# GpSimd copies the index columns of its own gathers, one column beside each gather, in place of ScalarE's copies

## The chip, the core and the metric

The kernel runs on one core of one Trainium2 chip. A time is the device time of one execution in microseconds (us). The engines are called as the profile calls them: PE is TensorE's matmul, PEld its weight load, DVE is VectorE, ACT is ScalarE, POOL is GpSimd, SP is SyncE, the queue that issues plain DMAs. GpSimd issues the indirect DMAs, the gathers by index, and the profile counts the time that an indirect DMA takes on GpSimd as busy time of that engine.

## What is computed

The reference is a graph network of two layers over 6250 nodes of 128 numbers and 206,250 edges that stand sorted by their destination (`src`, `dst`). Cut to what matters:

```
# layer 0
msg = edge_weight[:, None] * x[src]
agg = segment_sum(msg, dst)
x = layernorm(x + (relu((x + agg) @ W1 + b1) @ W2 + b2))
# layer 1, three hops; agg = x at first, rel = edge_emb[edge_type]
h, t = agg[src], agg[dst]
att = sum((h @ q_w) * tanh((rel * t) @ k_w), axis=1)
w = softmax of att over the edges of one src
agg = segment_sum(w[:, None] * rel * t, src) / count
agg = agg / norm(agg)
out = out + agg + x
# at the end
x = layernorm(x + out)
```

`x[src]` and `agg[dst]` are the gathers that this case is about: 128 rows of 512 bytes each, fetched by 128 row numbers.

## The kernel before

The edges are put into slots: 1664 tiles of 128 edges, four tiles to a group (`GROUP`), so 416 groups (`z.slot_groups`). Four stages run over these groups one after the other: layer 0 (`vector_l0`, `scalar_l0`, `tensor_l0`) and three hops (`vector_hop`, `scalar_hop`, `tensor_hop`; `hop` 0, 1, 2; the first one also fetches the types of the edges and keeps what it makes of them for the other two). Between the stages, and ahead of the first, stand short stretches that sort, build tables or work on nodes; each stage is a block of its own, and an engine enters it after a barrier of all engines.

Each engine has its own written-out order, and semaphores tie the engines together. There is no scheduler: an engine does its instructions in the order in which the code writes them.

In every stage `pool_rows` is all that GpSimd runs, apart from a few short DMAs behind layer 0. For each group it issues four indirect DMAs, one per tile (line 683). A DMA reads one column of `idx`, 128 row numbers, one in each partition, and brings 128 rows of `of` (the input `x` in layer 0, `node_rows` in the hops) into slot g of `rows`, a ring of eight groups (`RING`). The first eight groups are written out, then a loop of 51 turns issues eight groups a turn.

`idx` is a ring of four places of eight columns, each for two groups (`BATCH`). ScalarE fills it: `first_idx` (line 713) fills the whole ring at the start of a stage with four copies, and `scalar_idx` (line 719) copies eight columns of `others`, the table of all row numbers of the stage, whenever two groups are done. Ahead of the gathers of a group GpSimd waits for three things: that the product made from the old rows of this slot is done (`s_free`: `s_rt` in layer 0, `s_made` in the hops), that the columns are copied (`s_copy_idx`, every second group), and that the engines have come to the group `behind` before this one (`s_step`: `s_acc`, 5 groups, in layer 0; `s_rtt`, 4 groups, in the hops). The counts that it waits for stand in registers, which it adds to once a group.

Who needs the rows: ScalarE in layer 0 (line 1487, `weighed` from `rows`), VectorE in the hops (line 1886, `rt` from `tails`). In a hop the chain goes on from `rt` to TensorE (line 1973, transposes), ScalarE (line 2014), TensorE (line 1967), ScalarE (line 2009), TensorE (line 1952), VectorE (lines 1893 and 1902), ScalarE (line 2031) and so on, each some groups behind the one before it.

Of the kernel before, what the change touches and what calls it, by code (L numbers as in the profile page):

```python
# [7 lines left out]
ACT = mybir.ActivationFunctionType  # L8
# [3 lines left out]
I32 = mybir.dt.int32  # L12
# [3 lines left out]
P = 128  # L16
BANK = 512
GROUP = BANK // P
UNROLL = 4
AHEAD = 2  # L20
RING = 8
TURN = 8
BATCH = 2
WIDE = P + 1
HOPS = 3
LN_EPS = 1e-5
# [99 lines left out]
def done(lag, per=1):  # L126
    return lambda i: per * (i - lag + 1) if i >= lag else 0
# [101 lines left out]
def gnn_two_layers(nc, x, src, dst, edge_type, edge_weight, w1, b1, w2, b2, edge_emb, q_w, k_w, out):  # L229
    z = Sizes(x.shape[0], src.shape[0], x.shape[1], edge_emb.shape[0])  # L230
    assert z.D == P and z.T * 2 == P and z.groups % UNROLL == 0
    top = ExitStack()
    with top:
# [3 lines left out]
        def tensor(ctx, name, shape, dt=F32):  # L237
            return ctx.enter_context(nc.sbuf_tensor(name, shape, dt))
# [8 lines left out]
        node_rows = dram("node_rows", (z.NP, z.D))  # L247
# [422 lines left out]
        sp_tail = [sem(f"sp_tail{i}") for i in range(RING)]  # L670
        s_copy_idx, s_taken, s_acc, s_rt = sem("s_copy_idx"), sem("s_taken"), sem("s_acc"), sem("s_rt")
# [3 lines left out]
        def stretch(a):  # L675
            return slice(a, min(a + BANK, z.slot_tiles))

        def pool_rows(e, name, rows, idx, of, s_free, s_step, behind):

            def gather(g):  # L680
                b, first = g // BATCH, g % BATCH * GROUP
                for t in range(GROUP):
                    e.indirect_dma_start(out=rows[:, g, t, :], out_offset=None, in_=of,  # L683
                                         in_offset=bass.IndirectOffsetOnAxis(ap=idx[:, b, first + t:first + t + 1], axis=0)).then_inc(sp_tail[g].h, 16)

            for g in range(RING):
                if g % BATCH == 0:
                    e.wait_ge(s_copy_idx.h, s_copy_idx.at(g // BATCH + 1))
                if g > behind:
                    e.wait_ge(s_step.h, s_step.at(g - behind))  # L690
                gather(g)
            freed, copied, stepped = (e.alloc_register(f"{n}_{name}") for n in ("freed", "copied", "stepped"))
            e.reg_mov(freed, s_free.at(1))
            e.reg_mov(copied, s_copy_idx.at(RING // BATCH + 1))
            e.reg_mov(stepped, s_step.at(RING - behind))
            with e.Fori(0, z.slot_groups // RING - 1):
                for g in range(RING):
                    e.wait_ge(s_free.h, s_free.at(1))
                    e.wait_ge(s_free.h, freed)
                    if g % BATCH == 0:  # L700
                        e.wait_ge(s_copy_idx.h, copied)
                    e.wait_ge(s_step.h, stepped)
                    gather(g)
                    e.reg_add(freed, freed, 1)
                    e.reg_add(stepped, stepped, 1)
                    if g % BATCH == 0:
                        e.reg_add(copied, copied, 1)
            for r in (freed, copied, stepped):
                e.free_register(r)

        def first_idx(e, others, idx):
            for b in range(RING // BATCH):
                e.activation(idx[:, b, :], others[:, b * BATCH * GROUP:(b + 1) * BATCH * GROUP], ACT.Copy).then_inc(s_copy_idx.h, 1)

        def scalar_idx(s, others, idx, s_free, lag=0):

            if s.i > lag and s.live(lag) and (s.i - lag) % BATCH == 0:
                s.wait_ge((s_free, done(lag + 1)))
                s.e.activation(idx[:, ((s.i - lag) // BATCH - 1) % (RING // BATCH), :],
                               others[:, bass.ds(s.at(lambda i: GROUP * (i - lag + RING - BATCH)), BATCH * GROUP)], ACT.Copy)\  # L720
                    .then_inc(s_copy_idx.h, 1)

        def load_sections(s, e_type, at_section, most, lag, first=0, count=GROUP):
            _, values = nc.values_load_multi_w_load_instructions(
# [19 lines left out]
        with ExitStack() as ctx:  # L744
# [102 lines left out]
                                      start=False, stop=True, skip_group_check=True)  # L847
                    mm.then_inc(s_summed.h, 1)

            others = tensor(ctx, "l0_others", [P, z.slot_tiles + (RING - BATCH) * GROUP], I32)  # L850
            weights = tensor(ctx, "l0_weights", [P, z.slot_tiles])
            low_of = tensor(ctx, "l0_low_of", [P, z.slot_tiles])
            at_wide = tensor(ctx, "l0_at_wide", [1, z.slot_tiles], I32)
# [309 lines left out]
            fetch, put = tensor(ctx, "runs_fetch", [P, K], I32), tensor(ctx, "runs_put", [P, K], I32)  # L1163
            run_words = tensor(ctx, "run_words", [P, RUNS, SPREAD], I32)
            inner = ExitStack()
            idx = tensor(inner, "l0_idx", [P, RING // BATCH, BATCH * GROUP], I32)
            rows = tensor(inner, "l0_rows", [P, RING, GROUP, z.D])
            weighed = tensor(inner, "l0_weighed", [P, 2, GROUP, z.D])
            hot = tensor(inner, "l0_hot", [P, 2, GROUP, P])
# [311 lines left out]
            def scalar_l0(s):  # L1481
                e = s.e
                if s.live(1):
                    g2, g4 = s.slot(1, 2), s.slot(1, RING)
                    s.wait_ge((sp_tail[g4], ring_count(1, RING, 16 * GROUP)), (s_acc, done(3)))
                    for t in range(GROUP):
                        last = e.activation(weighed[:, g2, t, :], rows[:, g4, t, :], ACT.Copy,  # L1487
                                            scale=weights[:, bass.ds(s.at(lambda i, t=t: GROUP * (i - 1) + t), 1)])
                    last.then_inc(s_rt.h, 1)
                scalar_idx(s, others, idx, s_rt)  # L1490
                scalar_laid(s)
                scalar_column(s)

# [14 lines left out]
            with nc.Block() as block:  # L1508
                @block.sync
                def _(e):  # L1510
                    sync_sort(e)

                @block.gpsimd
                def _(e):
                    pool_rows(e, "l0", rows, idx, x, s_rt, s_acc, 5)
                    pool_runs(e)

                @block.scalar
                def _(e):
                    first_idx(e, others, idx)  # L1520
                    phases(e, "ga", scalar_l0, z.slot_groups, steps, (TURN, 16 * GROUP, 5), TURN)

                @block.vector
                def _(e):
                    e.memset(counts[:, :], 0.0)
                    e.memset(head_counts[:, :], 0.0)
                    e.tensor_copy(from_psum, column[:, :]).then_inc(s_column.h, 1)
                    e.wait_ge(s_column.h, 2)
                    phases(e, "gv", vector_l0, z.slot_groups, steps, (TURN, GROUP * TURN, 5), TURN)
                    e.wait_ge(s_taken.h, z.slot_tiles)  # L1530

                @block.tensor
                def _(e):
                    phases(e, "gt", tensor_l0, z.slot_groups, steps, (TURN, GROUP * TURN), TURN)
            inner.close()
            s_copy_idx.base += (z.slot_groups + RING) // BATCH - 1
            for s in (s_rt, s_acc):
                s.base += z.slot_groups
            s_taken.base += z.slot_tiles
# [88 lines left out]
                s.base += node_groups  # L1628


        others = tensor(top, "tails_of_slots", [P, z.slot_tiles + (RING - BATCH) * GROUP], I32)
        parted = tensor(top, "parted", [P, z.slot_tiles])
        at_column = tensor(top, "at_column", [1, z.slot_tiles], I32)
        at_wide = tensor(top, "at_wide", [1, z.slot_tiles], I32)
# [147 lines left out]
        s_made, s_sums = sem("s_made"), sem("s_sums")  # L1782
        s_added_in = [sem(f"s_added_in{t}") for t in range(GROUP)]
        s_oht, s_rel, s_rtt, s_rts = sem("s_oht"), sem("s_rel"), sem("s_rtt"), sem("s_rts")
# [16 lines left out]
        for hop in range(HOPS):  # L1801
            with ExitStack() as ctx:
                qt = tensor(ctx, f"qt{hop}", [P, z.NP])
                idx = tensor(ctx, f"idx{hop}", [P, RING // BATCH, BATCH * GROUP], I32)
                tails = tensor(ctx, f"tails{hop}", [P, RING, GROUP, z.D])
                first = hop == 0
                rows_in = tensor(ctx, f"rows_in{hop}", [P, UNROLL, GROUP, 2, P], BF16) if first else None
# [230 lines left out]
                        s.e.activation(fade[:, g8, :], fall[:, g8, :], ACT.Exp).then_inc(s_fade.h, 1)  # L2038

                def scalar_hop(s):  # L2040
                    scalar_idx(s, others, idx, s_made, 2)
                    if first:
                        tanh(s, 3)
                        fading(s, 5)
                        copy_products(s, 2)
                        copy_relations(s, 1)
                        exponents(s, 4)
                        copy_weights(s, 5)
                    else:
                        copy_relations(s, 0)  # L2050
                        tanh(s, 4)
                        fading(s, 7)
                        copy_weights(s, 7)
                        exponents(s, 5)
                        copy_products(s, 2)
# [86 lines left out]
                with nc.Block() as block:  # L2142
# [12 lines left out]

                    @block.gpsimd
                    def _(e):
                        pool_rows(e, f"hop{hop}", tails, idx, node_rows, s_made, s_rtt, 4)

                    @block.vector  # L2160
                    def _(e):
# [8 lines left out]

                    @block.scalar
                    def _(e):
                        first_idx(e, others, idx)
                        scalar_q(e)
                        marked_pipeline(e, f"ha{hop}", scalar_hop, z.slot_groups, deep + 2, base, () if first else (pair_in,))
                        scalar_nodes(e)
                s_copy_idx.base += (z.slot_groups + RING) // BATCH - 1
                for s in (s_oht, s_rel, s_copied) if first else (s_copied,):
                    s.base += z.slot_groups
                for s in (s_made, s_rtt, s_rts, s_kw, s_th, s_att, s_min, s_low, s_exp, s_et, s_ets, s_sums, s_stepped, s_fall, s_fade, *s_added_in):  # L2180
# [56 lines left out]
```

## Time and profile before

| | us |
|---|---|
| median of three executions | 8858.4 (8858.12 to 8860.58) |
| the profiled execution | 8870.15 |
| its span, from the first instruction to the last | 8868.3 |
| GpSimd busy | 6411.4 (72% of the span) |
| TensorE matmul busy | 7143.3 (81%) |
| VectorE busy | 6547.1 (74%) |
| ScalarE busy | 6067.6 (68%) |

All times of rows are of the profiled execution. Layer 0's gathers run from about 170 to 2275 us, those of the hops from about 2439 to 4525, 4577 to 6655 and 6709 to 8786 us. The busy shares are means over stages that are not alike, so they don't tell what bounds a stage. The idle time before a group of instructions is listed with what ended it; "issue" means that the engine waited for nothing that the profile shows. Register operations, branches and waits of an engine's sequencer don't count as busy.

### The profile page before, as it was taken

To read this page: it belongs to the slowest core of one execution; us is meant where nothing else is said; L and a number is where in the kernel's file an instruction comes from. 1 tells how busy PE (TensorE), PEld (TensorE's weight loads), DVE (VectorE), ACT (ScalarE), POOL (GpSimd) and SP (SyncE) were. 2 spreads that over 40 slices of the span, in tenths; PEclk is the share of its full clock that TensorE was granted. 3 is DMA by queue.
4 is the path that set the end of the run, shared out by engine and by line. 5 is a ranking of instruction groups with operands and counts; after the bars stand their busy time and mean duration, and the time that the engine had idled before them with its cause. 6 is when DMAs were issued, how large, how long until landed. Compare 5 with 4: busy or idle time off the path is not lost. (4 is left out here: it accounts for less than half of the span.)

```text
span 8868.3 us, 205218 instructions
## 1 busy us (share of the span) xinstructions
PE 7143.3 (81%) x47197; PEld 5395.5 (61%) x47197; DVE 6547.1 (74%) x27980; ACT 6067.6 (68%) x15908; POOL 6411.4 (72%) x6757
## 2 busy tenths in 40 slices
PE   2777777767499999999978888888886888888886
PEld 2555555555377777777756666666665666666664
DVE  4888888887678777777776666666666666666667
ACT  0788888888467666666656666666665666666665
POOL 4777777777377777777757777777775777777774
PEclk8788777787699999999989999999998999999998
DMA  3222222222178777777766666666665666666664
GB/s 79 54 54 53 54 54 54 54 54 53 53 223 241 236 236 235 236 236 235 235 182 186 184 184 183 184 184 183 184 182 156 184 184 184 183 185 184 184 184 128
DMA packets 1180943, 1401.10 MB, mean 158 GB/s; under 512 B 216215, under 2 KB 883640, under 8 KB 1180472
## 3 DMA queue, kind: packets, MB, share of 16 engines
q1 hardware_dynamic: 963734, 951.33, 34.4%
q0 software_dynamic: 216064, 444.28, 20.6%
q10 hardware_dynamic: 876, 2.56, 0.1%
q8 instruction: 89, 1.46, 0.1%
q14 instruction: 180, 1.47, 0.1%
HBM read 888.87 MB, written 183.76 MB: 121 GB/s over the span
## 5 line engine op out<-in xcount | busy, mean ns | idle before, releaser
L683 POOL DMA_INDIRECT tails<-node_rows,idx x4992 | 4716.4, 945 | 1650.6 <-issue 1467.0
L2031 ACT ACTIVATE weight<-att,low 128x128 f32<-128x128 f32 x4992 | 1594.9, 390 | 1345.9 <-DVE low L1902 1059.9
L1878 DVE SCALAR_TENSOR_TENSOR acc<-acc,fade,banks 128x129 f32 x4992 | 1738.3, 348 | 734.0 <-issue 203.9
L683 POOL DMA_INDIRECT l_rows<-in_x_dram,l_idx x1664 | 1601.0, 962 | 531.3 <-issue 478.7
L1982 PE MATMUL banks<-rt,weight_t 128*128 128x129 f32 x9984 | 1579.4, 288 | 228.1 <-DVE acc L1878 197.0
L1982 PEld LDWEIGHTS banks<-rt,weight_t 128*128 128x128 f32 x9984 | 1273.4, 191 | 480.5 <-DVE acc L1878 258.8
L1886 DVE TENSOR_TENSOR rt<-banks,tails 128x512 f32<-128x512 f32 x1248 | 861.6, 690 | 781.5 <-DMA tails<-node_rows,idx 759.4
L1952 PE MATMUL banks<-right,window 128*128 128x128 f32 x9984 | 1327.7, 276 | 0.3
L1967 PE MATMUL banks<-rtt,k_sb 128*128 128x512 f32 x2496 | 1282.9, 596 | 12.1 <-ACT right L2009 11.6
L1952 PEld LDWEIGHTS banks<-right,window 128*128 128x128 f32 x9984 | 1215.5, 192 | 6.8 <-issue 2.1
L1973 PE MATMUL banks<-ident,rt 128*128 128x128 f32 x4992 | 781.2, 279 | 530.6 <-ACT rtt L2014 482.8
L1893 DVE CUSTOM_DVE_ANT_0 att<-banks,agg 128x128 f32<-128x128 f32 x4992 | 1150.8, 287 | 31.2 <-PE banks L1952 30.2
L1973 PEld LDWEIGHTS banks<-ident,rt 128*128 128x128 f32 x4992 | 543.5, 142 | 679.7 <-DVE rt L1886 649.0
L1961 PEld LDWEIGHTS banks<-ident,weight 128*128 128x128 f32 x4992 | 590.3, 141 | 468.9 <-issue 436.7
L1499 PE MATMUL banks<-l_weighed,l_hot 128*128 128x128 f32 x3328 | 655.5, 359 | 247.0 <-issue 182.8
L1499 PEld LDWEIGHTS banks<-l_weighed,l_hot 128*128 128x128 f32 x3328 | 568.2, 258 | 366.5 <-issue 318.6
L1347 PE MATMUL banks<-in_column,paid 128*64 128x256 f16 x3328 | 572.5, 330 | 259.4 <-ACT in_column L1336 213.3
L1487 ACT ACTIVATE l_weighed<-l_rows,l_weights 128x128 f32<-128x128 f32 x1664 | 531.2, 389 | 365.1 <-DMA l_rows<-in_x_dram,l_idx 359.7
L1961 PE MATMUL banks<-ident,weight 128*128 128x128 f32 x4992 | 772.0, 277 | 3.8 <-ACT weight_t L2004 3.4
L2009 ACT ACTIVATE right<-banks 128x512 f32<-128x512 f32 x1248 | 723.3, 580 | 22.7 <-PE banks L1967 17.6
L2004 ACT ACTIVATE weight_t<-banks 128x512 f32<-128x512 f32 x1248 | 724.0, 580 | 2.1 <-PE banks L1961 2.1
L2014 ACT ACTIVATE rtt<-banks 128x512 f32<-128x512 f32 x1248 | 721.0, 578 | 1.5 <-PE banks L1973 1.5
(317 smaller groups left out, 9450.0 us busy)
## 6 DMA issues: line engine op xcount, KB each, us to landing
window<-qt SPq DMA_DIRECT2D x4992, 64.0 KB
agg<-pairs_kept SPq DMA_DIRECT2D x832, 384.0 KB
pairs_kept<-agg SPq DMA_DIRECT2D x416, 384.0 KB
rows_in<-tile_rows SPq DMA_DIRECT2D x208, 512.0 KB
tails<-node_rows,idx POOLq DMA_INDIRECT x4992
l_rows<-in_x_dram,l_idx POOLq DMA_INDIRECT x1664
node_rows<-agg SPq DMA_DIRECT2D x6, 1024.0 KB, 6.0
node_rows<-agg SPq DMA_DIRECT2D x3, 1088.0 KB, 8.2
```

The source lines that it names most:

```text
L683: e.indirect_dma_start(out=rows[:, g, t, :], out_offset=None, in_=of, in_offset=bass.IndirectOffsetOnAxis(ap=idx[:, b, first + t:first + t ...
L1499: mm = s.e.matmul(bank[g2][:, t * P:t * P + P], hot[:, g2, t, :], weighed[:, g2, t, :], start=True, stop=True)
L1878: e.scalar_tensor_tensor(to, to, fade[:, g8, t:t + 1], bank[b_acc + t // 2][:, t % 2 * WIDE:t % 2 * WIDE + WIDE], ALU.mult, ALU.add).then_ ...
L1886: s.e.tensor_tensor(rt[:, g8, :, 0:z.D], of, tails[:, g8, :, :], ALU.mult).then_inc(s_made.h, 1)
L1893: last = s.e.tensor_tensor_reduce(att[:, g2, t, :], bank[b_att][:, t * P:t * P + P], mask_in(g8)[:, t, :], 1.0, START, ALU.add, ALU.min, t ...
L1952: mm = s.e.matmul(bank[b_att][:, t * P:t * P + P], window[:, g4, t, :], right[:, g2, t * P:t * P + P], start=True, stop=True)
L1961: mm = s.e.transpose(bank[b_et][:, t * P:t * P + P], weight[:, g2, t, :], ident[:, :])
L1967: s.e.matmul(bank[b_kw][:, :], k_sb[:, :], rtt[:, s.slot(lag, 2), :], start=True, stop=True).then_inc(s_kw.h, 1)
L1973: mm = s.e.transpose(bank[b_rtt][:, t * P:t * P + P], rt[:, s.slot(lag, RING), t, 0:z.D], ident[:, :])
L1982: mm = s.e.matmul(bank[b_acc + t // 2][:, t % 2 * WIDE:t % 2 * WIDE + WIDE], weight_t[:, s.slot(lag, 2), t, :], rt[:, s.slot(lag, RING), t ...
L2004: s.e.activation(weight_t[:, s.slot(lag, 2), :, :].rearrange("p t d -> p (t d)"), bank[b_et][:, :], ACT.Copy).then_inc(s_ets.h, 1)
L2031: last = s.e.activation(weight[:, g2, t, :], att[:, g2, t, :], ACT.Exp, scale=-1.0, bias=low[:, g8, t + 1:t + 2])
```

## The change

GpSimd fills `idx` itself. `idx` becomes a ring of eight places of four columns, one place a group. At the start of a stage GpSimd copies 32 columns with one instruction and waits for it; from then on it issues, right behind every gather of tile t of group g, a copy of one column of `others`: the column of tile t of group g + 2 (`AHEAD`). In the loop the place of that column hangs on the turn, so a register operation stands ahead of each copy. The fourth copy of a group raises `s_copy_idx`, and the gathers of a group wait for the copies that were issued two groups before. `first_idx` and `scalar_idx` are gone from ScalarE. The wait on `s_free` is gone, and with it its register; the wait on `s_step` stays as it was. `others` has 8 columns of padding at its end, before 24.

```
+            def copy_column(g, t, at):
+                copy = e.tensor_copy(idx[:, (g + AHEAD) % RING, t:t + 1], others[:, bass.ds(at + GROUP * (g + AHEAD) + t, 1)])
+                if t == GROUP - 1:
+                    copy.then_inc(s_copy_idx.h, 1)
+
+            e.tensor_copy(idx[:, :, :].rearrange("p g t -> p (g t)"), others[:, 0:RING * GROUP]).then_inc(s_copy_idx.h, 1)
+            e.wait_ge(s_copy_idx.h, s_copy_idx.at(1))
             for g in range(RING):
-                if g % BATCH == 0:
-                    e.wait_ge(s_copy_idx.h, s_copy_idx.at(g // BATCH + 1))
                 if g > behind:
                     e.wait_ge(s_step.h, s_step.at(g - behind))
-                gather(g)
...
+                for t in range(GROUP):
+                    gather(g, t)
+                    if g >= RING - AHEAD:
+                        copy_column(g, t, 0)
...
-            with e.Fori(0, z.slot_groups // RING - 1):
+            with e.Fori(0, z.slot_groups // RING - 1) as turn:
                 for g in range(RING):
-                    e.wait_ge(s_free.h, s_free.at(1))
-                    e.wait_ge(s_free.h, freed)
-                    if g % BATCH == 0:
-                        e.wait_ge(s_copy_idx.h, copied)
+                    e.wait_ge(s_step.h, s_step.at(1))
                     e.wait_ge(s_step.h, stepped)
-                    gather(g)
-                    e.reg_add(freed, freed, 1)
+                    e.wait_ge(s_copy_idx.h, copied)
+                    for t in range(GROUP):
+                        gather(g, t)
+                        copy_column(g, t, turn * (RING * GROUP) + RING * GROUP)
+                    e.reg_add(copied, copied, 1)
                     e.reg_add(stepped, stepped, 1)
-                    if g % BATCH == 0:
-                        e.reg_add(copied, copied, 1)
...
-        def first_idx(e, others, idx):
-            for b in range(RING // BATCH):
-                e.activation(idx[:, b, :], others[:, b * BATCH * GROUP:(b + 1) * BATCH * GROUP], ACT.Copy).then_inc(s_copy_idx.h, 1)
-
-        def scalar_idx(s, others, idx, s_free, lag=0):
-
-            if s.i > lag and s.live(lag) and (s.i - lag) % BATCH == 0:
-                s.wait_ge((s_free, done(lag + 1)))
-                s.e.activation(idx[:, ((s.i - lag) // BATCH - 1) % (RING // BATCH), :],
-                               others[:, bass.ds(s.at(lambda i: GROUP * (i - lag + RING - BATCH)), BATCH * GROUP)], ACT.Copy)\
-                    .then_inc(s_copy_idx.h, 1)
```

What GpSimd has in a row for two groups in the loop of a hop, before (DMA is a gather, ISA the register operation of line 704, a wait belongs to the instruction that it stands on):

```order
L683 DMA tails<-node_rows,idx 128x128 [waits s_copy_idx,s_rtt,s_made]
L683 DMA tails<-node_rows,idx 128x128 x3
L704 ISA
L683 DMA tails<-node_rows,idx 128x128 [waits s_rtt,s_made]
L683 DMA tails<-node_rows,idx 128x128 x3
L704 ISA
```

And after, for one group (COPY is the new copy, and the ISA of line 684 its register operation):

```order
L680 DMA tails<-node_rows,idx 128x128 [waits s_copy_idx,s_rtt]
L684 ISA
L684 COPY idx<-tails_of_slots 128x1
L680 DMA tails<-node_rows,idx 128x128
L684 ISA
L684 COPY idx<-tails_of_slots 128x1
L680 DMA tails<-node_rows,idx 128x128
L684 ISA
L684 COPY idx<-tails_of_slots 128x1
L680 DMA tails<-node_rows,idx 128x128
```

Gathers that stood one behind the other now have a copy and a register operation between them, and the wait on `s_made` is gone.

## Rows read from the trace of the kernel before

**Rows 1.** Groups by line, GpSimd: busy us, mean ns, idle before, releasers.

```profile
L683 POOL DMA_INDIRECT tails<-node_rows,idx x4992 | 4716.4, 945 | 1650.6 <-issue 1467.0 <-ACT idx L713 125.0 <-PE banks L1973 30.1
L683 POOL DMA_INDIRECT l_rows<-in_x_dram,l_idx x1664 | 1601.0, 962 | 531.3 <-issue 478.7 <-PE banks L1499 28.0 <-ACT l_idx L713 24.6
```

**Rows 2.** Timeline of GpSimd in hop 1: start us, us, what, idle before.

```profile
6000.39 0.94 POOL L683 DMA_INDIRECT tails<-node_rows,idx  x1 [0.30 <-issue]
6001.64 0.94 POOL L683 DMA_INDIRECT tails<-node_rows,idx  x1 [0.30 <-issue]
6002.89 0.94 POOL L683 DMA_INDIRECT tails<-node_rows,idx  x1 [0.30 <-issue]
6004.14 0.95 POOL L683 DMA_INDIRECT tails<-node_rows,idx  x1 [0.30 <-issue]
6005.39 0.94 POOL L683 DMA_INDIRECT tails<-node_rows,idx  x1 [0.30 <-issue]
```

**Rows 3.** Waits of GpSimd, whole span: us in total, times, longest us.

```profile
POOL tails L683 <- issue: 1467.0, 4813, 0.3
POOL tails L683 <- ACT idx L713: 125.0, 3, 53.8
POOL l_rows L683 <- issue: 478.7, 1571, 0.3
```

**Rows 4.** Busy time by engine inside layer 0 and the three hops.

```profile
core 0: us, PE busy (x) PEld busy (x) DVE busy (x) ACT busy (x) POOL busy (x), PEclk, DMA share, GB/s
200.00:2200.00 2000.00, 1434.71 (x10139) 1093.01 (x10138) 1660.36 (x5054) 1624.46 (x3725) 1519.16 (x1579) 0.78 0.21 54
2500.00:4500.00 2000.00, 1972.45 (x13659) 1481.03 (x13658) 1578.11 (x7630) 1399.11 (x3814) 1512.93 (x1599) 1.00 0.79 237
4700.00:6600.00 1900.00, 1567.26 (x9893) 1187.20 (x9892) 1315.37 (x6474) 1291.00 (x3614) 1436.08 (x1523) 1.00 0.65 184
```

**Rows 5.** Waits of VectorE in hop 1, and of ScalarE in layer 0.

```profile
DVE rt L1886 <- DMA tails<-node_rows,idx: 324.8, 380, 1.3
...
ACT l_weighed L1487 <- DMA l_rows<-in_x_dram,l_idx: 324.3, 366, 3.8
```

**Rows 6.** Groups by line, ScalarE: the index copies.

```profile
L719 ACT ACTIVATE idx<-tails_of_slots 128x8 int32 (+1 forms) x621 | 121.6, 196 | 0.0
L719 ACT ACTIVATE l_idx<-l_others 128x8 int32<-128x8 int32 (+1 forms) x207 | 43.2, 209 | 16.5
L713 ACT ACTIVATE idx<-tails_of_slots 128x8 int32<-128x8 int32 x12 | 1.5, 196 | 39.3 <-PEq L2142 32.7 <-PEq L1669 6.5
L713 ACT ACT_TABLE_LOAD x1 | 1.3, 1283 | 12.6 <-PEq L1110 12.6
```

**Rows 7.** Waits of ScalarE, whole span.

```profile
ACT weight L2031 <- DVE low L1902: 1059.9, 733, 2.3
ACT agg L2021 <- DVE rt L1886: 557.7, 401, 9.7
```

**Rows 8.** Timeline of GpSimd ahead of the stages: its small instructions.

```profile
0.24 0.10 POOL L2226 MEMSET const-float32-0.0<- 128x1 f32 x1 [0.24 <-issue]
0.27 0.10 POOL L2226 MEMSET const-float32-1.0<- 128x1 f32 x1
0.30 0.11 POOL L2226 MEMSET const-bfloat16-1.0<- 128x1 bf16 x1
...
1.18 0.12 POOL L271 IOTA row<- 128x1 f32 x1
...
2390.46 0.14 POOL L1685 IOTA row_base<- 128x13 f32 x1
2390.56 0.14 POOL L1687 IOTA tile_base<- 128x13 f32 x1
2390.64 0.11 POOL L1689 MEMSET tails_of_slots<- 128x24 int32 x1
```

**Rows 9.** Operations of GpSimd's sequencer: its register operations (line 704) and branches (line 696).

```profile
L704 POOLq FUSED_REGOPS  x1632: 42/46/58, 196.3 to 8771.2; - x182
...
L696 POOLq COMPARE_BRANCH  x204: 44/50/55, 231.4 to 8771.3; - x102
```

More of the change, by code:

```diff
@@ L22 @@
 TURN = 8
-BATCH = 2
 WIDE = P + 1
@@ L676, in stretch, with pool_rows, gather @@
             return slice(a, min(a + BANK, z.slot_tiles))
[L678 to L684, printed above, removed]
+        def pool_rows(e, name, rows, idx, others, of, s_step, behind):
+            def gather(g, t):
+                e.indirect_dma_start(out=rows[:, g % RING, t, :], out_offset=None, in_=of,
+                                     in_offset=bass.IndirectOffsetOnAxis(ap=idx[:, g % RING, t:t + 1], axis=0)).then_inc(sp_tail[g % RING].h, 16)
+            def copy_column(g, t, at):
[4 more added lines that the diff above has]
+            e.wait_ge(s_copy_idx.h, s_copy_idx.at(1))
@@ L686, in pool_rows @@
             for g in range(RING):
-                if g % BATCH == 0:
-                    e.wait_ge(s_copy_idx.h, s_copy_idx.at(g // BATCH + 1))
                 if g > behind:
                     e.wait_ge(s_step.h, s_step.at(g - behind))
-                gather(g)
-            freed, copied, stepped = (e.alloc_register(f"{n}_{name}") for n in ("freed", "copied", "stepped"))
-            e.reg_mov(freed, s_free.at(1))
-            e.reg_mov(copied, s_copy_idx.at(RING // BATCH + 1))
+                for t in range(GROUP):
+                    gather(g, t)
+                    if g >= RING - AHEAD:
+                        copy_column(g, t, 0)
@@ L695, in pool_rows @@
+            copied, stepped = (e.alloc_register(f"{n}_{name}") for n in ("copied", "stepped"))
+            e.reg_mov(copied, s_copy_idx.at(2))
             e.reg_mov(stepped, s_step.at(RING - behind))
-            with e.Fori(0, z.slot_groups // RING - 1):
+            with e.Fori(0, z.slot_groups // RING - 1) as turn:
                 for g in range(RING):
-                    e.wait_ge(s_free.h, s_free.at(1))
-                    e.wait_ge(s_free.h, freed)
-                    if g % BATCH == 0:
-                        e.wait_ge(s_copy_idx.h, copied)
+                    e.wait_ge(s_step.h, s_step.at(1))
@@ L708, in pool_rows @@
-            for r in (freed, copied, stepped):
+            for r in (copied, stepped):
                 e.free_register(r)
-        def first_idx(e, others, idx):
-            for b in range(RING // BATCH):
-                e.activation(idx[:, b, :], others[:, b * BATCH * GROUP:(b + 1) * BATCH * GROUP], ACT.Copy).then_inc(s_copy_idx.h, 1)
-        def scalar_idx(s, others, idx, s_free, lag=0):
-            if s.i > lag and s.live(lag) and (s.i - lag) % BATCH == 0:
-                s.wait_ge((s_free, done(lag + 1)))
-                s.e.activation(idx[:, ((s.i - lag) // BATCH - 1) % (RING // BATCH), :],
-                               others[:, bass.ds(s.at(lambda i: GROUP * (i - lag + RING - BATCH)), BATCH * GROUP)], ACT.Copy)\
-                    .then_inc(s_copy_idx.h, 1)
@@ L848, in tensor_sum @@
                     mm.then_inc(s_summed.h, 1)
-            others = tensor(ctx, "l0_others", [P, z.slot_tiles + (RING - BATCH) * GROUP], I32)
+            others = tensor(ctx, "l0_others", [P, z.slot_tiles + AHEAD * GROUP], I32)
             weights = tensor(ctx, "l0_weights", [P, z.slot_tiles])
@@ L1165, in gnn_two_layers @@
             inner = ExitStack()
-            idx = tensor(inner, "l0_idx", [P, RING // BATCH, BATCH * GROUP], I32)
+            idx = tensor(inner, "l0_idx", [P, RING, GROUP], I32)
             rows = tensor(inner, "l0_rows", [P, RING, GROUP, z.D])
@@ L1489, in scalar_l0 @@
                     last.then_inc(s_rt.h, 1)
-                scalar_idx(s, others, idx, s_rt)
                 scalar_laid(s)
@@ L1514, in _ @@
                 def _(e):
-                    pool_rows(e, "l0", rows, idx, x, s_rt, s_acc, 5)
+                    pool_rows(e, "l0", rows, idx, others, x, s_acc, 5)
                     pool_runs(e)
@@ L1519, in _ @@
                 def _(e):
-                    first_idx(e, others, idx)
                     phases(e, "ga", scalar_l0, z.slot_groups, steps, (TURN, 16 * GROUP, 5), TURN)
@@ L1535, in gnn_two_layers @@
             inner.close()
-            s_copy_idx.base += (z.slot_groups + RING) // BATCH - 1
+            s_copy_idx.base += z.slot_groups - RING + AHEAD + 1
             for s in (s_rt, s_acc):
@@ L1628, in gnn_two_layers @@
                 s.base += node_groups
-        others = tensor(top, "tails_of_slots", [P, z.slot_tiles + (RING - BATCH) * GROUP], I32)
+        others = tensor(top, "tails_of_slots", [P, z.slot_tiles + AHEAD * GROUP], I32)
         parted = tensor(top, "parted", [P, z.slot_tiles])
@@ L1803, in gnn_two_layers @@
                 qt = tensor(ctx, f"qt{hop}", [P, z.NP])
-                idx = tensor(ctx, f"idx{hop}", [P, RING // BATCH, BATCH * GROUP], I32)
+                idx = tensor(ctx, f"idx{hop}", [P, RING, GROUP], I32)
                 tails = tensor(ctx, f"tails{hop}", [P, RING, GROUP, z.D])
@@ L2040, in scalar_hop @@
                 def scalar_hop(s):
-                    scalar_idx(s, others, idx, s_made, 2)
                     if first:
@@ L2157, in _ @@
                     def _(e):
-                        pool_rows(e, f"hop{hop}", tails, idx, node_rows, s_made, s_rtt, 4)
+                        pool_rows(e, f"hop{hop}", tails, idx, others, node_rows, s_rtt, 4)
                     @block.vector
@@ L2172, in _ @@
                     def _(e):
-                        first_idx(e, others, idx)
                         scalar_q(e)
@@ L2176, in _ @@
                         scalar_nodes(e)
-                s_copy_idx.base += (z.slot_groups + RING) // BATCH - 1
+                s_copy_idx.base += z.slot_groups - RING + AHEAD + 1
                 for s in (s_oht, s_rel, s_copied) if first else (s_copied,):
```

## The prediction

> **What bounds the kernel now.** I read the groups by line first, then the timeline of the engine that they point at, then its waits, then the busy times by stage. The page's shares mislead: GpSimd is busy 72% of the span, less than TensorE with 81%. But its two gather groups take 4716.4 + 1601.0 us of busy time and 1650.6 + 531.3 us of idle time in front of them [rows 1], 8499.3 us together, 96% of the span of 8868.3 us. That idle time is no slack. The timeline shows gathers that start every 1.25 us, 0.94 us busy and then 0.30 us idle, with "issue" as the cause [rows 2], and the list of waits shows the same 0.3 us as the longest of 4813 such gaps in the hops and of 1571 in layer 0 [rows 3]. So a gather costs 1.25 us on GpSimd, whatever its record counts as busy. Leaving out the waits at the starts of the stages (125.0 + 24.6 us [rows 1]), 6656 gathers took 8349.7 us, 1.254 us each, 5.02 us a group of four.
>
> The stages are paced by this. A group of hop 0 has 1972.45 us / (1599 / 4) = 4.93 us of matmuls and 3.95 us of VectorE, one of hop 1 has 4.12 us of matmuls (1567.26 / 380.75) and one of layer 0 has 4.21 us of VectorE (1660.36 / 394.75) [rows 4]; all are below 5.02. The consumers say it too: VectorE waits for the gathered rows 380 times in a stretch of hop 1 and ScalarE 366 times in layer 0 [rows 5]. What is put on GpSimd between two gathers is paid in full; what is taken from ScalarE is not.
>
> **What the change removes.** ScalarE loses 828 copies in the loops, 121.6 + 43.2 us, and 16 at the starts of the stages, some 2 us [rows 6]. None of it lies on the path: ScalarE itself stands waiting for VectorE (1059.9 us for `low`, 557.7 us for `rt` [rows 7]). I count 0. The wait on `s_made` or `s_rt` is gone from GpSimd; the gaps that end with work of another engine inside the stages are 30.1 and 28.0 us in all [rows 1] and mostly the same 0.3 us that stand there anyway, so this is 0 as well. At the starts GpSimd copies 32 columns itself in place of waiting for ScalarE's copy of 0.196 us; small instructions of GpSimd take 0.11 to 0.14 us [rows 8], so that is even. Only in layer 0 did a table load of 1.283 us stand ahead of ScalarE's copies on this path [rows 6]: -1.3 us, once.
>
> **What it adds.** Per stage 8 copies in the written-out part (groups 6 and 7) and 51 x 32 in the loop: 1640, times four stages 6560, each between two gathers. Each has a register operation of the sequencer, 46 ns as those that stand there now [rows 9]. Those and the branches lie in the 0.30 us gap already and don't stretch it [rows 3], so I count the register operations at 0; without that cover they would cost 6560 x 0.046 = 302 us. The new wait for `s_copy_idx` is for copies eight gathers older, some 5 us earlier on the same engine: 0. If it ever held, the four gathers behind it, and with them every consumer, would wait.
>
> The copy itself (128 x 1, int32, read and written in SBUF) has no like in the trace. From below: small MEMSETs start 0.03 us behind one another, IOTAs of 13 columns 0.08 to 0.10 us [rows 8]. From above: a copy that brings a gap of its own like a gather's, 0.30 us [rows 2], and the 0.14 us of a small instruction [rows 8], 0.44 us. The nearest row is the IOTA of 128 x 1, 0.12 us from start to end; a copy has in addition to fetch what it writes, so I take the whole duration and not the shorter spacing: 0.12 us.
>
> Sum: 6560 x 0.12 = 787.2 us, less 1.3 us. Against the span 8868.3 + 785.9 = 9654.2 us; the profiled execution took 1.85 us more than its span and lay 11.75 us above the median, so 9644.3 us, **9644 us**, 9% more. A group then takes 5.02 + 0.48 = 5.50 us, and no other engine reaches that, so nothing hides the copies and nothing adds to them. If the granted clock of the hops (1.00) fell to that of layer 0 (0.78 [rows 4]) while TensorE idles more, hop 1's matmuls would need 4.12 / 0.78 = 5.28 us, still below; hop 0's would need 6.32 us and add 0.82 x 416 = 341 us, which the upper end covers.
>
> The Trainium skill has two rules on this term. Perfetto Trace Analysis, section GPSIMD Engine Instruction, says not to trust the span of a GpSimd instruction and to time it by the spacing of consecutive starts; by that the price is the 0.03 to 0.10 us above, 197 to 656 us, a time of 9055 to 9513 us. The trace agrees that spans overlap in [rows 8]. GPSIMD Engine Reference, section 7 (Performance pitfalls for Q7 kernels), says that a small read command costs about 102 cycles that don't overlap the one before it, 85 ns at 1.2 GHz as an estimate; by that alone the copies add 558 us, a time of 9415 us. No row before shows it.
>
> **The rivals.** (1) The copies run at the spacing of small instructions, 0.03 to 0.08 us: the rule on spacing above leads the same way. For it: GpSimd overlaps its small instructions [rows 8]. Against: those fetch nothing. 9055 to 9383 us.
> (2) The copy breaks the rhythm: the gather behind it can't be prepared while the copy runs, so a copy has a gap of its own. For it: the 0.30 us behind every gather is due to nothing that the profile shows, and a second kind of instruction may bring one too. Against: small instructions have no such gap between them. 0.20 to 0.44 us, 8857 + 1312 to 8857 + 2886: 10170 to 11745 us.
> (3) Not slower: the copy runs inside the 0.30 us that GpSimd idles behind each gather anyway. It decides as long as a copy takes less than 0.30 us and the gap is a delay of the sequencer and not work of the engine that the record leaves out. For it: register operations and branches do fit into the gap [rows 3, 9]. Against: these are the sequencer's own, while a copy needs the engine; and a gap that never varies, with or without such operations in it, looks like work of the gather. Then only the 1.3 us are left: 8857 us. That GpSimd is not the bound, and ScalarE's relief counts, is excluded by [rows 1 to 4].
>
> **How the numbers follow.** The forecast, 0.08 to 0.20 us a copy, 9383 to 10170 us, has 57%; rival 1 17%, rival 2 18%, rival 3 8%. The range starts at rival 1's lower end, 9055, and leaves out rival 3. Above it goes into rival 2 up to 0.28 us a copy, 8857 + 1837 = 10694, rounded to 10700, and leaves out two thirds of rival 2, 12%. 20% is left out in all. A measurement of this kernel tells about 0.2% from no change. Slower by more than that are the forecast and rivals 1 and 2, 92%. Rival 3 gives -0.02%, within it: 6%, and 2% I leave for a faster time, where gathers start sooner for a reason that no row shows.
>
> **What would show it.** Right: gathers start 1.37 us apart in the hops with one COPY of line 684 between them, gaps in GpSimd's row no longer than 0.3 us, the 6656 gathers and their copies still over 95% of a span near 9650 us, TensorE busy some 74% of the span, and more waits of VectorE's `rt` for the gathers. Rival 1 shows a spacing of 1.28 to 1.33 us, rival 2 one of 1.45 to 1.69 us, rival 3 1.25 us. The forecast is wrong above all if the price of the copy is not a small instruction's, or if the copies turn out to lie in the gap.

## The result, and the profile after

The changed kernel takes 9414.7 us (median of 8 runs, 9410.6 to 9417.0) against 8862.3 us (8 runs) for the kernel before: ratio 1.0623, interval 1.0612 to 1.0635, so 552 us slower. The prediction said 9644 us, 9055 to 10700. The way and the cause were as forecast; the price of a copy was put too high, 0.12 us where 552.4 us over 6560 copies make 0.084 us. The runs below are mostly single executions, each set against the kernel before on the same chip; there are three chips, and the kernel before took 8857 to 8878 us on them.

The groups of GpSimd by line in the changed kernel (as [rows 1] before; line 680 is the gather, 684 the copy):

```profile
L680 POOL DMA_INDIRECT tails<-node_rows,idx x4992 | 4870.6, 976 | 788.8 <-issue 592.9 <-POOL idx L684 189.3 <-PE banks L1961 4.7
L680 POOL DMA_INDIRECT l_rows<-in_x_dram,l_idx x1664 | 1638.1, 984 | 262.7 <-issue 198.6 <-POOL l_idx L684 62.6 <-PE banks L1488 0.9
L684 POOL COPY idx<-tails_of_slots 128x1 int32 (+1 forms) x4920 | 952.9, 194 | 31.4
L684 POOL COPY l_idx<-l_others 128x1 int32 (+1 forms) x1640 | 340.9, 208 | 10.5
```

The idle time put to the copies here (`POOL idx L684`) is no new wait. It is about 0.155 us for each of 1223 gathers, as the other gaps in front of a gather are:

```profile
POOL tails L680 <- POOL idx L684: 189.3, 1223, 0.2
```

Gathers, copies and the idle time in front of them add up to 8895.9 us, 95% of the span of 9407.9 us. Before it was 8499.3 us, with 149.6 us of waits for ScalarE at the starts of the stages in it; after, the waits at the starts stand in front of the copy of 32 columns (line 688), outside these rows. Leaving them out on both sides, 8349.7 us became 8895.9 us: 546 us more, the whole of the change. A copy's record is 0.194 us long, but the idle time in front of the gathers of the hops fell from 1525.6 us (1650.6 us less the 125.0 us of waits at the starts [rows 1]) to 788.8 us, so the records can't simply be added up.

The timeline of GpSimd in hop 1 (as [rows 2]):

```profile
6000.88 0.98 POOL L680 DMA_INDIRECT tails<-node_rows,idx  x1 [0.15 <-POOL idx L684]
6001.86 0.19 POOL L684 COPY idx<-tails_of_slots 128x1 int32 x1
6002.21 0.98 POOL L680 DMA_INDIRECT tails<-node_rows,idx  x1 [0.15 <-issue]
6003.19 0.19 POOL L684 COPY idx<-tails_of_slots 128x1 int32 x1
6003.54 0.97 POOL L680 DMA_INDIRECT tails<-node_rows,idx  x1 [0.16 <-issue]
```

Gathers start 1.33 us apart, before 1.25 us: 0.08 us a copy. A row of the gather is 0.98 us long, before 0.94, and a gap of 0.15 us is left where 0.30 us stood.

The timeline at layer 0's start shows the step itself, since its first 25 gathers have no copy between them:

```profile
193.69 0.94 POOL L680 DMA_INDIRECT l_rows<-in_x_dram,l_idx  x1 [0.30 <-issue]
194.93 0.94 POOL L680 DMA_INDIRECT l_rows<-in_x_dram,l_idx  x1 [0.30 <-PE banks L1488]
195.89 0.19 POOL L684 COPY l_idx<-l_others 128x1 int32<-128x1 int32 x1
196.23 0.97 POOL L680 DMA_INDIRECT l_rows<-in_x_dram,l_idx  x1 [0.15 <-issue]
197.20 0.20 POOL L684 COPY l_idx<-l_others 128x1 int32<-128x1 int32 x1
197.56 0.98 POOL L680 DMA_INDIRECT l_rows<-in_x_dram,l_idx  x1 [0.16 <-issue]
```

1.24 us from gather to gather without a copy, 1.30 us over the first copy, 1.33 us from the second on. These copies have fixed addresses and no register operation ahead of them, and cost the same as those in the loop.

The consumers wait longer for the rows. The waits of VectorE from 4900 to 6800 us, in hop 1, and of ScalarE from 200 to 2200 us, in layer 0 (as [rows 5], stretches as long as those):

```profile
DVE rt L1874 <- DMA tails<-node_rows,idx: 410.2, 350, 2.3
```

```profile
ACT l_weighed L1477 <- DMA l_rows<-in_x_dram,l_idx: 514.9, 368, 4.1
```

Before they were 324.8 us (380 waits) and 324.3 us (366). The waits are longer, not more. Layer 0 and two hops by engine, each stretch inside its stage (columns as in [rows 4]):

```profile
200.00:2350.00 2150.00, 1516.39 (x10185) 1153.14 (x10184) 1678.37 (x5083) 1584.89 (x3554) 1892.98 (x3175) 0.73 0.20 50
2640.00:4780.00 2140.00, 2060.70 (x13708) 1506.59 (x13707) 1613.07 (x7652) 1377.57 (x3627) 1880.86 (x3210) 1.00 0.75 222
4900.00:7000.00 2100.00, 1671.18 (x10307) 1249.16 (x10306) 1373.92 (x6740) 1358.98 (x3568) 1845.56 (x3161) 0.99 0.61 173
```

All other engines are busy for a smaller share of each stage: TensorE 96% of hop 0 where it was 99%, and 80% of hop 1 where it was 82%. The granted clock is 0.73 in layer 0 (0.78 before) and 1.00 and 0.99 in these hops, so the falling clock that the prediction weighed for the hops did not come.

### The profile page after: what moved, and what is told of

Its sections match the earlier page's. It is cut to its first block and busy times, and to the rows that moved or that the text cites. A ratio compares the mean times of both kernels' runs of the same rounds, so it can differ in the third digit from the quotient of the medians.

```text
span 9407.9 us, 216038 instructions
## 1 busy us (share of the span) xinstructions
PE 7389.9 (79%) x47197; PEld 5497.7 (58%) x47197; DVE 6596.5 (70%) x27980; ACT 6011.9 (64%) x15064; POOL 7896.5 (84%) x13321
## 5 line engine op out<-in xcount | busy, mean ns | idle before, releaser
L680 POOL DMA_INDIRECT tails<-node_rows,idx x4992 | 4870.6, 976 | 788.8 <-issue 592.9
L1970 PE MATMUL banks<-rt,weight_t 128*128 128x129 f32 x9984 | 1610.2, 290 | 344.6 <-DVE acc L1866 316.3
L680 POOL DMA_INDIRECT l_rows<-in_x_dram,l_idx x1664 | 1638.1, 984 | 262.7 <-issue 198.6
L1955 PE MATMUL banks<-rtt,k_sb 128*128 128x512 f32 x2496 | 1306.7, 606 | 10.9 <-ACT right L1997 10.9
L1488 PE MATMUL banks<-l_weighed,l_hot 128*128 128x128 f32 x3328 | 688.1, 372 | 412.2 <-issue 369.0
L684 POOL COPY idx<-tails_of_slots 128x1 int32 (+1 forms) x4920 | 952.9, 194 | 31.4
L1488 PEld LDWEIGHTS banks<-l_weighed,l_hot 128*128 128x128 f32 x3328 | 595.8, 269 | 535.1 <-issue 509.4
L1337 PE MATMUL banks<-in_column,paid 128*64 128x256 f16 x3328 | 611.6, 346 | 209.0 <-ACT in_column L1326 166.2
```

Source lines behind the costliest of these rows:

```text
L680: e.indirect_dma_start(out=rows[:, g % RING, t, :], out_offset=None, in_=of, in_offset=bass.IndirectOffsetOnAxis(ap=idx[:, g % RING, t:t + ...
L684: copy = e.tensor_copy(idx[:, (g + AHEAD) % RING, t:t + 1], others[:, bass.ds(at + GROUP * (g + AHEAD) + t, 1)])
L1488: mm = s.e.matmul(bank[g2][:, t * P:t * P + P], hot[:, g2, t, :], weighed[:, g2, t, :], start=True, stop=True)
L1955: s.e.matmul(bank[b_kw][:, :], k_sb[:, :], rtt[:, s.slot(lag, 2), :], start=True, stop=True).then_inc(s_kw.h, 1)
L1970: mm = s.e.matmul(bank[b_acc + t // 2][:, t % 2 * WIDE:t % 2 * WIDE + WIDE], weight_t[:, s.slot(lag, 2), t, :], rt[:, s.slot(lag, RING), t ...
```

## The experiments

Three theories of why a copy with a record of 0.19 us costs 0.08 us were set against one another at first. S: an instruction between two gathers costs its own share of the engine, which its record overstates. H: the record is right, but some 0.11 us of it lies in the 0.30 us gap. T: any instruction there costs the same, for breaking the rhythm.

**A MEMSET in place of the copy.** The kernel before, with the line marked + (and, as in the next runs, a semaphore that keeps the scratch tile's writes apart):

```
                     e.indirect_dma_start(out=rows[:, g, t, :], ...).then_inc(sp_tail[g].h, 16)
+                    more = e.memset(extra[:, g, t, :], 0)
```

> The kernel before, with a MEMSET of one column of a scratch tile behind every gather (6656 of them), on GpSimd; ScalarE still copies the indices. Theory S (a small instruction between two gathers costs its own share of the engine, which its record overstates): a MEMSET starts 0.03 us behind the one before it in the trace of before, so 6656 x 0.03 = 200 us, about 9060 us, gathers 1.28 us apart. Theory H (of the record of a small instruction some 0.11 us falls into the 0.30 us gap and only the rest is paid: 0.19 - 0.11 = 0.08 us for the copy): a MEMSET of 0.10 us costs nothing, about 8860 us, 1.25 us apart. Theory T (any instruction between two gathers breaks their rhythm at one price): 0.08 us as for a copy, about 9400 us, 1.33 us apart.

8862.6 us against 8864.5 us for the kernel before on the same chip: nothing. The timeline of GpSimd:

```profile
6000.48 0.12 POOL L687 MEMSET extra<- 128x1 int32 x1
6000.80 0.94 POOL L685 DMA_INDIRECT tails<-node_rows,idx  x1 [0.19 <-issue]
6001.74 0.12 POOL L687 MEMSET extra<- 128x1 int32 x1
6002.05 0.94 POOL L685 DMA_INDIRECT tails<-node_rows,idx  x1 [0.19 <-issue]
```

The MEMSET stands in the gap, the gap is shorter by its length, and the gathers keep their 1.25 us. T falls, and so does S, which had forecast 9060 us. So part of the gap does hide work, which the prediction's rival 3 had said of the copy.

**The copy alone.** The same place, with `e.tensor_copy(extra[:, g, t, :], others[:, t:t + 1])`.

> The kernel before, with a copy of one column from a fixed place into a scratch tile behind every gather: the copy alone, without the register operation ahead of it, while ScalarE still makes its own copies. If the copy is the whole cause: 6656 x 0.081 = 539 us, about 9400 us, gathers 1.33 us apart. If the register operation (46 ns) is part of the price: 0.035 us a copy, about 9095 us. If the relief of ScalarE hid a part of the price in the changed kernel: above 9400 us by that part.

9450.2 us against 8864.5 us, 0.088 us a copy. The timeline of GpSimd in hop 1:

```profile
6000.69 0.98 POOL L685 DMA_INDIRECT tails<-node_rows,idx  x1 [0.15 <-issue]
6001.68 0.19 POOL L687 COPY extra<-tails_of_slots 128x1 int32<-128x1 int32 x1
6002.03 0.98 POOL L685 DMA_INDIRECT tails<-node_rows,idx  x1 [0.15 <-PE banks L1983]
```

It is 1.33 to 1.34 us from gather to gather. The copy alone makes the whole loss; no price of the register operation is to be seen. The 0.088 us are 0.004 us more than a copy costs in the changed kernel, 25 us over all copies or 0.3% of the time. That could be ScalarE's own copies, which are still made here; one execution on each side does not tell.

**A second copy beside the first.** The changed kernel, with one more copy into a scratch tile in `copy_column`.

> The changed kernel with a second copy, from a fixed place into a scratch tile, beside each of its 6560. Theory S: the second costs what the first does, 6560 x 0.081 = 531 us more, about 9945 us, gathers 1.41 us apart. Theory H: the gap is used up by the first, so the second is paid by its whole record, 0.19 us, 1246 us more, about 10660 us, 1.52 us apart. Theory T: the rhythm is broken already, so the second costs the spacing of small instructions, 0.03 us, about 9610 us, 1.36 us apart.

10188.0 us; 773 us for 6560 second copies, 0.118 us each, over the whole kernel (0.128 us in layer 0, 0.123 us in hop 0 and 0.11 us in hops 1 and 2, by the mean distance of the gathers). The timeline of GpSimd in hop 1:

```profile
6000.88 0.19 POOL L685 COPY idx<-tails_of_slots 128x1 int32 x1
6001.01 0.17 POOL L686 COPY extra<-tails_of_slots 128x1 int32<-128x1 int32 x1
6001.34 0.98 POOL L681 DMA_INDIRECT tails<-node_rows,idx  x1 [0.15 <-issue]
6002.32 0.19 POOL L685 COPY idx<-tails_of_slots 128x1 int32 x1
6002.45 0.17 POOL L686 COPY extra<-tails_of_slots 128x1 int32<-128x1 int32 x1
6002.78 0.98 POOL L681 DMA_INDIRECT tails<-node_rows,idx  x1 [0.15 <-issue]
```

1.44 us between gathers, 0.11 us more than with one copy. Neither S (0.08) nor H (0.19) nor T (0.03): the copy is dearer than it looked with one, and cheaper than its record.

**A copy of 32 columns.**

> The kernel before, with a copy of 32 columns in place of one behind every gather. If the price is fixed by instruction: 0.08 us as for one column, about 9400 us. If the columns are paid at the rate of the trace's large MEMSET (2048 columns in 1.80 us, 0.9 ns each): 0.081 + 31 x 0.0009 = 0.109 us, about 9590 us, gathers 1.36 us apart.

9620.8 us against 8864.5 us, 0.114 us a copy; 1.36 us between gathers. 31 more columns cost 0.03 us, 0.9 ns each: the price of a copy of one column is nearly all a price of the instruction.

**More MEMSETs.** Two further theories stood now: H2, a slack of about 0.03 us that is used up first; and R, that only an instruction which reads SBUF holds up a gather. One MEMSET of 128 columns, then four of one column:

```
+                    for c in range(4):
+                        more = e.memset(extra[:, g % 2, t, c:c + 1], 0)
```

> The kernel before, with a MEMSET of 128 columns of a scratch tile behind every gather in place of one column. Theory H2 (about 0.03 us of the gap is slack; what a small instruction takes beyond that is paid: a second copy took 0.11 us, a first 0.11 - 0.03 = 0.08, a MEMSET of one column 0.03 - 0.03 = 0): 0.03 + 127 x 0.0009 - 0.03 = 0.11 us, 6656 x 0.11 = 760 us, about 9620 us, gathers 1.36 us apart. Theory R (only an instruction that reads SBUF holds up the gather behind it; one that only writes runs beside it): nothing, about 8865 us, 1.25 us apart. Theory H (0.11 us of the gap is slack, counted by records; a MEMSET of 128 columns has a record of 0.20 us): 0.09 us, 600 us, about 9465 us, 1.34 us apart.

> The kernel before, with four MEMSETs of one column behind every gather in place of one. Theory H2: three more at the spacing of small MEMSETs, 0.03 to 0.04 us, 0.09 to 0.12 us a gather, 600 to 800 us, 9465 to 9665 us, gathers 1.34 to 1.37 us apart. Theory R: nothing, about 8865 us, 1.25 us apart.

9419.7 and 9182.7 us against 8878.5 us for the kernel before on their chip: 0.081 and 0.046 us a gather. R falls: MEMSETs are paid too, once there is enough of them. The MEMSET of 128 columns leaves the gathers 1.33 us apart:

```profile
6000.63 0.95 POOL L685 DMA_INDIRECT tails<-node_rows,idx  x1 [0.16 <-POOL extra L687]
6001.58 0.22 POOL L687 MEMSET extra<- 128x128 int32 x1
6001.97 0.95 POOL L685 DMA_INDIRECT tails<-node_rows,idx  x1 [0.16 <-issue]
```

H, with 9465 us, came nearest to this one, but it had the second copy at 0.19 us, where 0.118 us was measured. H2 had the form right and the slack too small, as the next pair shows, which was set to measure it:

> The kernel before, with two MEMSETs of one column of a scratch tile behind every gather. Theory L (a line with a slack: small MEMSETs start 0.029 us behind one another; one cost nothing and four cost 0.046 us, so 4 x 0.029 - 0.046 = 0.07 us of the gap is slack): 2 x 0.029 is below it, nothing, about 8865 us, gathers 1.249 us apart. Theory N (no slack beyond the first: each further MEMSET costs a third of 0.046 us): 0.015 us, 100 us, about 8965 us, 1.264 us apart.

> The kernel before, with eight MEMSETs of one column behind every gather. Theory L: 8 x 0.029 - 0.070 = 0.162 us, 1078 us, about 9945 us, gathers 1.41 us apart. Theory N: 7 x 0.015 = 0.107 us, 714 us, about 9580 us, 1.356 us apart.

8865.5 us with two, within 0.1% of the 8857.4 us of the kernel before, and 9984.9 us with eight. The timelines of GpSimd in hop 1 with two, four and eight:

```profile
6000.26 0.94 POOL L685 DMA_INDIRECT tails<-node_rows,idx  x1 [0.16 <-issue]
6001.19 0.15 POOL L688 MEMSET extra<- 128x1 int32 x2
6001.50 0.94 POOL L685 DMA_INDIRECT tails<-node_rows,idx  x1 [0.16 <-issue]
```

```profile
6000.36 0.94 POOL L685 DMA_INDIRECT tails<-node_rows,idx  x1 [0.15 <-issue]
6001.30 0.21 POOL L688 MEMSET extra<- 128x1 int32 x4
6001.66 0.94 POOL L685 DMA_INDIRECT tails<-node_rows,idx  x1 [0.15 <-issue]
```

```profile
6000.93 0.95 POOL L685 DMA_INDIRECT tails<-node_rows,idx  x1 [0.15 <-issue]
6001.88 0.31 POOL L688 MEMSET extra<- 128x1 int32 x8
6002.34 0.95 POOL L685 DMA_INDIRECT tails<-node_rows,idx  x1 [0.15 <-issue]
```

The gathers are 1.25, 1.30 and 1.41 us apart: 0, 0.046 and 0.16 us more by the medians. From four to eight a MEMSET costs 0.0285 us, what the spacing of [rows 8] had said; and 8 x 0.0285 - 0.16 = 0.07 us is the slack. By the times of the whole kernel eight cost 0.169 us and a MEMSET 0.031 us, since some gathers of that run stand 0.5 to 1.0 us later than the rest (19 of them in hop 1); the slack is then 0.08 us.

The gap itself shrinks by more than the slack, from 0.30 to 0.15 us, and never falls under that. The two go together if one keeps apart what a MEMSET's record takes, 0.113 us, and what it costs, 0.0285 us: 0.07 us of slack and the 0.085 us between them make the 0.155 us. Which part of a record holds up the engine no run shows.

**A third copy**, to see whether the price of the second was a rule.

> The changed kernel with two more copies, from a fixed place into a scratch tile, beside each of its 6560. The first cost 0.081 us and the second 0.111 us. Theory L (the first used up what slack there was, 0.111 us is the price of a copy): a third costs 0.111 us as well, 728 us above the kernel with two, about 10915 us, gathers 1.55 us apart. If copies grow dearer as they fill the gap, the third is paid by its record of 0.18 us: 1180 us above, about 11370 us, 1.62 us apart.

10970.8 us: 783 us for the third copies, 0.119 us each, where the price of the second had given 728 us. In the timeline of GpSimd:

```profile
6000.99 0.98 POOL L681 DMA_INDIRECT tails<-node_rows,idx  x1 [0.15 <-issue]
6001.97 0.20 POOL L685 COPY idx<-tails_of_slots 128x1 int32 x1
6002.10 0.29 POOL L687 COPY extra<-tails_of_slots 128x1 int32<-128x1 int32 x2
6002.54 0.98 POOL L681 DMA_INDIRECT tails<-node_rows,idx  x1 [0.15 <-issue]
```

1.55 us between gathers, 0.11 us more than with two. By the medians of hop 1 the second copy starts 0.130 us behind the first, the third 0.118 us behind the second, and the gathers stand 0.115 us farther apart. So a further copy costs 0.11 to 0.12 us of the engine, and not its record. The first costs 0.08 us, though 0.07 us of slack are there for it. In the timelines the gather behind a copy is longer, 0.98 us in place of 0.94 us, which a MEMSET of one column does not make it: 0.11 + 0.03 - 0.07 = 0.07 us, with 0.01 us left over. The slack in this sum was measured with MEMSETs and is carried over to copies. Why the gather behind a copy is longer stays open; no run took that apart.

**No copies at all**: the kernel before without `scalar_idx` and without the waits on `s_copy_idx` in the loop, so that its gathers fetch the rows of the first eight groups over and over.

> The kernel before without any index copy in the loops, on ScalarE or on GpSimd, and without the waits for them: every gather after the first eight groups fetches the rows of the first eight again, which changes the values and nothing of the amount of work. It shows what ScalarE's copies and the waits for them cost before. If GpSimd's gathers alone set the time: 0 to -2 us against the kernel before, gathers 1.249 us apart. If the relief of ScalarE were worth something: up to some 165 us less, what its copies took.

8878.2 us against 8878.5 us, ratio 1.0002 (0.9993 to 1.0011). What ScalarE did for the indices cost nothing that can be measured, and so nothing was to be had by moving it, to whatever place.

**A copy by group.**

```
+                if t < GROUP - 1:
+                    return
+                copy = e.tensor_copy(idx[:, (g + AHEAD) % RING, :], others[:, bass.ds(at + GROUP * (g + AHEAD), GROUP)])
-                copy = e.tensor_copy(idx[:, (g + AHEAD) % RING, t:t + 1], others[:, bass.ds(at + GROUP * (g + AHEAD) + t, 1)])
```

> The changed kernel with one copy of four columns a group, behind the group's last gather, in place of four copies of one: 1640 copies instead of 6560. If the price is one of instructions: 1640 x (0.082 + 3 x 0.0009) = 139 us above the kernel before, about 9002 us, 1.6% slower, three gathers of a group 1.25 us apart and the fourth 1.33 us. If it is one of columns copied: as the changed kernel, about 9415 us.

9018.5 us, ratio 1.0157 (1.0142 to 1.0173), 140 us more than the kernel before, as expected for a price by instruction. The timeline of GpSimd in hop 1 spreads it otherwise than expected:

```profile
6001.31 0.94 POOL L680 DMA_INDIRECT tails<-node_rows,idx  x1 [0.30 <-issue]
6002.25 0.20 POOL L686 COPY idx<-tails_of_slots 128x4 int32 x1
6002.61 0.97 POOL L680 DMA_INDIRECT tails<-node_rows,idx  x1 [0.16 <-POOL idx L686]
6003.89 0.95 POOL L680 DMA_INDIRECT tails<-node_rows,idx  x1 [0.30 <-issue]
6005.15 0.95 POOL L680 DMA_INDIRECT tails<-node_rows,idx  x1 [0.31 <-issue]
6006.40 0.95 POOL L680 DMA_INDIRECT tails<-node_rows,idx  x1 [0.30 <-issue]
```

1.30 us over the copy and 1.28 us over the gather behind it, where the longer record lies, with its whole gap of 0.30 us behind it: 0.05 and 0.03 us, the two parts of the price of a copy, apart from one another. So the longer record is time that is really paid. No version beats the kernel before.

## Why the prediction was right, and where it was off

**GpSimd bounds every stage**: right. The gathers stand 1.249 us apart (median) in each of the four stages before, and 1.33 us after; what a run put between them beyond the slack came back in its time, and the copies removed from ScalarE brought nothing (no index copies: 1.0002).

**The register operations at 0, the waits at 0, the starts even**: right as far as the runs tell. The copy alone, without a register operation, cost what the changed kernel's did. (The last copy that a group waits for stands four gathers ahead of it and not eight, which changes nothing: the gaps are 0.155 us with that wait and without.)

**The copy at 0.12 us, from the IOTA's record**: off. 0.084 us was measured, so the term was 552 us where 787 us stood. The step that failed is "I take the whole duration and not the shorter spacing". The whole duration of a copy is 0.19 us, which would have made 1246 us; what a further copy costs is 0.11 to 0.12 us, near the spacing of 0.12 to 0.13 us at which copies start. That the record of an IOTA comes to about the same was luck. The second step that failed is the slack, which the sum put at nothing: 0.07 us of a copy lies in it, and 0.03 us come back as a longer gather. These errors of size partly met, and the term came out 235 us too high.

**Rival 3, the copy in the gap**: the gap does hide work, but 0.07 us of it and not 0.30 us. One or two MEMSETs go for free; a copy does not fit. The argument that a gap which never varies looks like the gather's own work holds for half of the gap by records, and for about three quarters by what the work in it costs.

**Rival 1, the spacing of small instructions**: its kind of price was right and its size too low. Its sign, gathers 1.28 to 1.33 us apart, came at its upper end, and 0.084 us lies just above its 0.08 us. Its lower end, 0.03 us, is what a MEMSET costs. **Rival 2, a gap of its own**: fell; the gap in front of a gather shrank to 0.15 us.

The Trainium skill's rule on spans (Perfetto Trace Analysis, GPSIMD Engine Instruction) is borne out: the records of a MEMSET and a copy are 0.12 and 0.19 us, the spacing says 0.0285 and 0.12 to 0.13 us and the price in the long run is 0.0285 and 0.11 to 0.12 us. Its figure for a small read (GPSIMD Engine Reference, section 7), 85 ns as an estimate, lies near the difference of these two prices, 0.111 - 0.0285 = 0.083 us; no run separated the read from the rest. The 9415 us that the prediction worked out from this figure alone match the measured time, but by luck: the second and the third copy cost 0.118 and 0.119 us, so the 0.084 us of the first are a sum in which the slack and the longer gather stand too.

**What should show it.** Gathers 1.33 us apart, not 1.37; within the hops hardly a gap over 0.3 us; gathers and copies 95% of the span, 96% with the waits at the starts counted as before. TensorE is busy 79% of the span, where 74% was said. A span that is shorter than forecast would by itself make it 76%; the rest is that the same 47197 matmuls took 7389.9 us where they had taken 7143.3 us, part of it in layer 0 at the lower granted clock.

## What to carry to other kernels

An engine that the profile's page shows busy 72% can be the bound: count the time from start to start of what it repeats, idle time included, before moving work onto it. To learn how much of a regular gap is free, put cheap instructions into it one after the other until the spacing grows; here two MEMSETs went in for nothing and four did not. What was moved off an engine that waits for others anyway earned nothing here, and one run without that work at all told the most that the move could bring.

## What the runs showed of the hardware that was not expected

The gap of 0.30 us in front of these indirect DMAs has 0.07 us in which GpSimd can do something else, and 0.15 us remained with everything that was tried, up to eight MEMSETs or three copies. A gather behind a copy takes 0.98 us in place of 0.94 us; behind MEMSETs of one column it stays at 0.94 to 0.95 us.

In layer 0 the copies are dearer, 0.208 us by record against 0.194 us. The timeline of the changed kernel there, VectorE's instruction and the copy beside it:

```profile
1006.59 0.42 DVE L1312 SCALAR_TENSOR_TENSOR paid<-in_row,pay 128x256 f16<-128x256 f16 x1
1006.61 0.43 POOL L684 COPY l_idx<-l_others 128x1 int32 x1
```

Counted from the records of the trace: of 1624 copies from 200 to 2400 us, inside layer 0, 153 have a record of more than 0.215 us, and 143 of these began while VectorE ran this instruction, which reads two tiles of SBUF. Of the 138 copies that began in its first 0.25 us 134 were held up, the earlier the longer (0.45 us at its start, 0.25 us at 0.2 us into it); of the 59 that began later only 9. What all 1624 took beyond 0.192 us is 26.5 us. Not all of that is new: of the 1664 gathers of layer 0 171 were held up before, 169 of them beside this instruction, and 98 after, and what they took beyond their median fell from 30 to 14 us. The Trainium skill (SBUF — State Buffer, Who interferes with whom) says that a VectorE instruction with two SBUF inputs contends with a GpSimd instruction that reads SBUF, and the trace agrees; no run took this instruction away, so it is an overlap that was counted and not a cause that was tried.
